# Cross-attention with a routed feed-forward layer: one inverse-root chain for two norms, and xh written earlier on VectorE

## The chip, the cores and the metric

The kernel runs on one core of a Trainium2 chip. The metric is the device time of one execution in microseconds (us); lower is better. The engines are TensorE (PE, with its weight loads shown apart as PEld), VectorE (DVE), ScalarE (ACT), GpSimd (POOL) and SyncE (SP). Each works through its own instruction stream in order, and they wait for one another on semaphores.

## The reference, cut to what matters

Input x is 8 x 512 x 256 (batches, tokens, channels), the context 8 x 64 x 256. There are 16 heads of 16 channels and two experts.

```python
# attention on layernorm(x); mask over the 64 keys
Q, K, V = norm(x) @ WQ + bQ, ctx @ WK + bK, ctx @ WV + bV
attn = softmax(where(mask == 0, -1e9, Qh @ Kh.T / sqrt(16)))
x = x + (attn @ Vh) @ WO + bO
# feed-forward on layernorm(x): one of two experts by token, and a shared one
xf = norm(x)
e = argmax(xf @ gate_w.T)
routed = relu(xf @ w1[e] + b1[e]) @ w2[e] + b2[e]
shared = relu(xf @ sw1 + sb1) @ sw2 + sb2
x = x + routed + shared
```

So there are two layer norms per batch. "Norm 1" stands ahead of the attention and "norm 2" ahead of the feed-forward layer. Each needs a mean and 1/sqrt(variance + eps) for each token.

## The kernel before, in words

A batch is 512 tokens, held as 4 groups (`TB` = 4) of 128 tokens, one token to a partition. The kernel's streams are written out by hand, one for each engine. What runs when is the order of the statements in each stream and the semaphore waits between them.

The eight batches go through a pipeline of two stages. `attention(b)` computes the attention of batch b, and interleaved with it the shared feed-forward work of batch f = b - 1. The first one (b = 0) and the last (b = 7) are written apart from the loop, which runs over b = 1 to 6. A second part, `routed`, follows and does the expert work on sorted tokens. The change doesn't touch it.

Matrix products that must be exact are split in a high part (fp32r, rounded by ScalarE) and a low part (the rest, by VectorE). That is why VectorE has steps called low: `hidden_split(f, c)`, c = 0 to 7, writes the low half `hl` of hidden chunk c; this text calls it "low c". Likewise `ffn_in_low` writes `x2l`, `queries_low` writes `xTl`, `z_low` writes `ZTl` and `project_q_low` writes `qTl`.

The work of norm 1 on VectorE is in three functions. `norm1_stats(b)` takes mean and variance of the four groups of X (4 BN_STATS, 4 BN_AGGR, into `mvA`). `norm1_root(b)` runs the inverse root on 4 columns. `norm1(b)` writes the normalised tokens `xh` (L628, four instructions of 128x256). Norm 2 has the same steps: `norm2_stats(b)` into `mvB`, then `norm2(b)`, which runs the inverse root and writes `row` (L698).

The inverse root (`inverse_root`, L594 to L604) is a chain of 11 tiny instructions: add eps, a first guess by integer arithmetic, and three Newton steps of three instructions. Each waits for the one before it. Its scratch `rv`, `rt` is shared by both norms.

In a loop batch the order on VectorE is: ... low 4, low 5, normalise 1, stats of norm 1 for b + 1, low 6, `slots(f)`, normalise 2, low 7, normalise 3, root of norm 1 for b + 1, `xh` of b + 1, `ZTl`, `xTl`, the shared output of two groups, `attended(b)` (adds the attention to X), stats of norm 2, `qTl`, root and `row` of norm 2, and then the masked maximum of the next batch.

On TensorE (lines L951 to L1100) the end of a loop batch reads: values of group 3, `down(f, 0)`, the transposes of Z (`z_T`, L1027, needs normalise 3), `down(f, 1)` (L1100), the transposes of `xh` of the next batch (`transposed_queries`, L951, needs `v_xh`), `project_out` (L1040, needs `ZTh` from ScalarE and `ZTl` from VectorE), `project_q` (L970), `down(f, 2)`, `scores(b + 1, 0)` (L990, needs `qTl` and the key blocks from GpSimd), `down(f, 3)`. The next batch then begins with the transposes of `row` (L1058).

GpSimd subtracts the maxima from the scores four times a batch (L341), copies token numbers into `row` (L347), issues four indirect DMAs that scatter the rows of batch f once `slots(f)` is written (L352), builds the key blocks of the next batch (L321 to L336), and adds the output bias to X of the next batch (L313, needs `v_xh`).

Of the kernel before, what the change touches and what calls it, by code (L numbers as in the profile page):

```python
# [23 lines left out]
P = 128  # L24


def attention_and_routed_ffn(nc, x, ctx, mask, WQ, bQ, WK, bK, WV, bV, WO, bO,
                             gate_w, w1, b1, w2, b2, sw1, sb1, sw2, sb2, out):
    B, S, C = x.shape
    KEYS = ctx.shape[1]  # L30
    H, D = 16, 16
    E, HID = w1.shape[0], w1.shape[3]
    KC = C // P
    TB = S // P
# [11 lines left out]
    EPS = 1e-5  # L46
# [13 lines left out]
    with es:  # L60
        def sb(name, shape, dt=F32):
            return es.enter_context(nc.sbuf_tensor(name, shape, dt))
# [90 lines left out]
        mvA, mvB = sb("mvA", [P, TB, 2]), sb("mvB", [P, TB, 2])  # L153
        rsA, rsB = sb("rsA", [P, TB]), sb("rsB", [P, TB])
        rv, rt = sb("rv", [P, TB]), sb("rt", [P, TB])
        mx = sb("mx", [P, 2, H])
        rec = sb("rec", [P, 2, H])
        gsc = sb("gsc", [P, TB])
# [429 lines left out]
        def _(dve):  # L588
            v = nc.vector

            def inverse_root(b, mv, rs, done):


                v.tensor_scalar(rv[:], mv[:, :, 1], EPS, None, ALU.add).then_inc(done, 1)  # L594
                dve.wait_ge(done, b * RSTEPS + 1)
                v.tensor_scalar(rs[:, :].bitcast(I32), rv[:, :].bitcast(I32), -0.5, float(0x5F3759DF),
                                ALU.mult, ALU.add).then_inc(done, 1)
                dve.wait_ge(done, b * RSTEPS + 2)
                for k in range(NEWTON):
                    v.tensor_tensor(rt[:], rs[:], rs[:], ALU.mult).then_inc(done, 1)  # L600
                    dve.wait_ge(done, b * RSTEPS + 3 * k + 3)
                    v.scalar_tensor_tensor(out=rt[:], in0=rt[:], scalar=-0.5, in1=rv[:], op0=ALU.mult, op1=ALU.mult).then_inc(done, 1)
                    dve.wait_ge(done, b * RSTEPS + 3 * k + 4)
                    v.scalar_tensor_tensor(out=rs[:], in0=rt[:], scalar=1.5, in1=rs[:], op0=ALU.add, op1=ALU.mult).then_inc(done, 1)  # L604
                    dve.wait_ge(done, b * RSTEPS + 3 * k + 5)

            def norm1_stats(b):
# [11 lines left out]

            def norm1_root(b):  # L620
                dve.wait_ge(s["v_mv1"], b + 1)
                inverse_root(b, mvA, rsA, s["v_rs1"])

            def norm1(b):
                if not isinstance(b, int) or b > 0:
# [52 lines left out]
            def norm2_stats(b):  # L678
# [48 lines left out]
            def ffn_in_low(f):  # L727
                for k in range(KC):
                    dve.wait_ge(s["a_x2h"], f * 2 + k + 1)
                    v.tensor_tensor(x2l[:, k, :], A[k], x2h[:, k, :].bitcast(F32), ALU.subtract).then_inc(s["v_x2l"], 1)  # L730

            def hidden_split(f, c, n=S):
                dve.wait_ge(s["a_hh"], f * 8 + c + 1)
                v.tensor_tensor(hl[:, c, 0:n], hf[:, c % 2, 0:n], hh[:, c, 0:n].bitcast(F32), ALU.subtract).then_inc(s["v_hl"], 1)  # L734
# [11 lines left out]
            def attention(b, first, last):  # L746
                f = b - 1
                if first:
                    masked_max(0, 0, True)
                    values_in(1)  # L750
                else:
                    ffn_in_low(f)
                masked_max(b, 1, first)
                if first:
                    values_in(2)
                    values_in(3)
                if not first:
                    hidden_split(f, 0)
                    hidden_split(f, 1)
                    gate(f)  # L760
                masked_max(b, 2, first)
                if not first:
                    hidden_split(f, 2)
                    choose(f)
                normalise(b, 0)
                if not first:
                    hidden_split(f, 3)
                masked_max(b, 3, first)
                if not first:
                    hidden_split(f, 4)  # L770
                    hidden_split(f, 5)
                normalise(b, 1)
                if not last:
                    norm1_stats(b + 1)
                if not first:
                    hidden_split(f, 6)
                    slots(f)
                    normalise(b, 2)
                if first:
                    norm1_root(1)  # L780
                    normalise(0, 2)
                    norm1(1)
                    normalise(0, 3)
                    dve.wait_ge(s["a_wqo"], 2)
                    v.tensor_tensor(wql[:], wq[:], wqh[:, :, :].bitcast(F32), ALU.subtract).then_inc(s["v_wqo"], 1)
                    v.tensor_tensor(wol[:], wo[:], woh[:, :, :].bitcast(F32), ALU.subtract).then_inc(s["v_wqo"], 1)
                    dve.wait_ge(s["p_wl"], 1)
                    queries_low(1)

                    for e in range(E):  # L790
                        dve.wait_ge(s["t_const"], e + 1)
                        v.tensor_tensor(crow[:, 1 - e, :], U[e][:, 0:C], crow_cur[:], ALU.add).then_inc(s["v_crow"], 1)
                    attended(0)
                    norm2_stats(0)
                    project_q_low(1)
                    norm2(0, True)
                    masked_max(1, 0, False)
                else:
# [6 lines left out]
                    if not last:  # L805
                        queries_low(b + 1)
                    shared_out(f, 0)
                    shared_out(f, 1)
                    attended(b)
                    norm2_stats(b)  # L810
                    if not last:
                        project_q_low(b + 1)
                    norm2(b, False)
                    shared_out(f, 2)
                    if not last:
                        masked_max(b + 1, 0, False)
                    shared_out(f, 3)


            for k in range(KC):  # L820
# [48 lines left out]
            attention(0, True, False)  # L869
            with dve.Fori(1, B - 1) as b:  # L870
                attention(b, False, False)
            attention(B - 1, False, True)
            ffn_in_low(B - 1)
            gate(B - 1)
            choose(B - 1)
# [416 lines left out]
```

## Time and profile before

| | |
|---|---|
| median of 3 runs | 647.97 us (645.12 to 648.34) |
| the profiled execution's own time | 648.92 us |
| its span | 647.1 us |
| PE busy | 605.2 us, 94% |
| DVE busy | 485.2 us, 75% |
| ACT busy | 316.8 us, 49% |
| POOL busy | 293.1 us, 45% |
| mean granted TensorE clock | 0.978 of full speed |

The rows are read as follows. In a row of the timeline the first number is the start in us from the span's start and the second the duration. Behind xN, in brackets, stands how long the engine sat idle ahead of it and what released it. Where a row holds several instructions, the duration runs from the first one's start to the last one's end. Back-to-back instructions overlap a little in these records, so the next row can start before this one's end. The six batches of the loop repeat with a period of 47.77 us, and most rows below are from one of them.

### The profile page before, as it was taken

The numbers are of one execution on the slowest core, as the hardware profiler recorded it, in microseconds if no ns is written. First come the engines' busy times: TensorE is split into PE (matmuls) and PEld (weight loads), VectorE is DVE, ScalarE is ACT, GpSimd is POOL, SyncE is SP. The second block draws the span as 40 slices with busy tenths as digits, with TensorE's granted clock in tenths as the row PEclk, the third lists the DMA queues.
The fourth block names the chain that finished last, engine by engine and source line by source line (L and its number), as shares of the span: only waits on it lengthen the run. The fifth ranks groups of instructions, "written<-read, shape, count | busy, mean of one in ns | idle before, by whom it ended". The sixth has DMA issues, their size and how long they took to land.

```text
span 647.1 us, 12180 instructions
## 1 busy us (share of the span) xinstructions
PE 605.2 (94%) x4204; PEld 537.5 (83%) x4204; DVE 485.2 (75%) x963; ACT 316.8 (49%) x477; POOL 293.1 (45%) x224
## 2 busy tenths in 40 slices
PE   5994799999999999999999999989999999999992
PEld 3784588888888888888888889688898899899892
DVE  4988898998898898898898885654657557457561
ACT  1361283273372372472472470639458557656650
POOL 3556136146136236236236231404665656657563
PEclk9996799999999999999999999989999999999997
DMA  8499300000000000000000000246552551552401
GB/s 288 173 259 196 118 2 34 34 0 33 32 0 33 32 0 33 32 0 33 32 0 33 32 2 34 93 144 229 204 184 92 215 203 52 212 211 91 185 21 37
DMA packets 25781, 58.85 MB, mean 91 GB/s; under 512 B 4704, under 2 KB 16992, under 8 KB 22944
## 3 DMA queue, kind: packets, MB, share of 16 engines
q1 hardware_dynamic: 19568, 44.77, 20.9%
q0 software_dynamic: 4896, 12.87, 5.6%
q10 hardware_dynamic: 1296, 0.93, 0.6%
q8 instruction: 12, 0.20, 0.1%
q14 instruction: 9, 0.07, 0.0%
HBM read 40.27 MB, written 17.60 MB: 89 GB/s over the span
## 4 chain that ended last, share of the span: by engine, by line
PE 48%; issue 20%; POOL 11%; DVE 9%; DMA 8%; ACT 1%; POOLq 1%; SPq 0%; DVEq 0%
PE ps L1080 14%; PE ps L1100 7%; PE ps L1018 6%; PE ps L990 4%; PE ps L1003 4%; PE ps L1040 4%; POOL out_dram L418 4%; DVE xh L628 3%; PE ps L970 3%; POOL shared_region L405 3%; POOL Zn L405 3%; DMA out_dram<-shared_region,ids_even 2%; DMA X<-in_x_dram 2%; PE ps L1058 2%; PE ps L951 1%
## 5 line engine op out<-in xcount | busy, mean ns | idle before, releaser
L734 DVE TENSOR_TENSOR hl<-hf,hh 128x512 fp32r<-128x512 f32 (+1 forms) x136 | 119.9, 890 | 77.5 <-ACT hh L491 77.5
L341 POOL TENSOR_TENSOR SC<-SC,mx 128x1024 f32<-128x1024 f32 x32 | 68.5, 2140 | 177.2 <-DVE mx L660 177.2
L490 ACT ACTIVATE hf<-ps,b_cur 128x512 f32<-128x512 f32 (+1 forms) x136 | 92.3, 679 | 102.7 <-PE ps L1080 89.8
L1100 PE MATMUL ps<-odd_w2h,hh 128*128 128x256 f32 x384 | 110.3, 287 | 0.0
L1100 PE MATMUL ps<-odd_w2l,hh 128*128 128x256 f32 x384 | 108.0, 281 | 0.0
L1100 PE MATMUL ps<-odd_w2h,hl 128*128 128x256 f32 x384 | 108.0, 281 | 0.0
L491 ACT ACTIVATE hh<-ps,b_cur 128x512 fp32r<-128x512 f32 (+1 forms) x136 | 91.9, 676 | 0.0
L1100 PEld LDWEIGHTS ps<-odd_w2h,hh 128*128 128x128 f32 x384 | 72.8, 190 | 1.2 <-ACT hh L491 0.2
L1100 PEld LDWEIGHTS ps<-odd_w2l,hh 128*128 128x128 f32 x384 | 72.7, 189 | 0.3
L1100 PEld LDWEIGHTS ps<-odd_w2h,hl 128*128 128x128 f32 x384 | 72.7, 189 | 0.0
L1080 PE MATMUL ps<-x2h,odd_w1h 128*128 128x512 f32 x192 | 65.4, 422 | 0.8 <-ACT x2h L480 0.8
L1018 PEld LDWEIGHTS ps<-vcur,PT 128*128 128x128 f32 x512 | 61.4, 192 | 2.5 <-ACT PT L470 0.5
L1080 PE MATMUL ps<-x2h,odd_w1l 128*128 128x512 f32 x192 | 60.8, 398 | 0.0
L1018 PE MATMUL ps<-vcur,PT 128*128 128x34 f32 x512 | 60.6, 274 | 0.0
L1080 PE MATMUL ps<-x2l,odd_w1h 128*128 128x512 f32 x192 | 60.3, 395 | 0.0
L352 POOL DMA_INDIRECT sorted_rows<-row,slot_i x32 | 34.8, 1087 | 44.2 <-DVE slot_i L723 36.9
L480 ACT ACTIVATE x2h<-ps 128x512 fp32r<-128x512 f32 x34 | 19.0, 617 | 62.0 <-PE ps L1058 62.0
L470 ACT ACTIVATE PT<-ps 128x512 f32<-128x512 f32 x64 | 35.0, 604 | 23.7 <-PE ps L1003 23.7
L1080 PEld LDWEIGHTS ps<-x2l,odd_w1h 128*128 128x128 f32 x192 | 36.3, 189 | 8.9
L1080 PEld LDWEIGHTS ps<-x2h,odd_w1l 128*128 128x128 f32 x192 | 36.3, 189 | 8.9
L1080 PEld LDWEIGHTS ps<-x2h,odd_w1h 128*128 128x128 f32 x192 | 32.2, 190 | 12.1 <-ACT hh L491 4.1
L1100 PE MATMUL ps<-even_w2h,hh 128*128 128x256 f32 x144 | 41.0, 285 | 0.5 <-DVE hl L734 0.4
(180 smaller groups left out, 1354.1 us busy)
## 6 DMA issues: line engine op xcount, KB each, us to landing
stage<-in_L_ffn_w_dram SPq DMA_DIRECT2D x18, 1024.0 KB, 5.8
sorted_rows<-fill SPq DMA_DIRECT2D x1, 4626.0 KB, 27.4
shared_region<-sorted_rows SPq DMA_DIRECT2D x9, 514.0 KB, 6.1
X<-in_x_dram SPq DMA_DIRECT2D x8, 512.0 KB, 4.2
resid<-X SPq DMA_DIRECT2D x8, 512.0 KB, 2.6
X<-in_L_ffn_w_dram SPq DMA_DIRECT2D x1, 2048.0 KB, 16.4
stage<-in_L_ffn_sw_dram SPq DMA_DIRECT2D x2, 1024.0 KB, 6.1
crow_cur<-crow SPq DMA_DIRECT2D x9, 128.0 KB, 2.0
```

Source lines behind the costliest of these rows:

```text
L341: g.tensor_tensor(sc, sc, mx[:, i % 2, :].unsqueeze(2).broadcast_to([P, H, KEYS]), ALU.subtract).then_inc(s["p_sub"], 1)
L352: g.indirect_dma_start(out=sorted_rows, out_offset=bass.IndirectOffsetOnAxis(ap=slot_i[:, j:j + 1], axis=0), in_=row[:, j, :], in_offset=N ...
L405: g.indirect_dma_start(out=rg[odd][:, j, :], out_offset=None, in_=resid, in_offset=bass.IndirectOffsetOnAxis(ap=ids[odd][:, j:j + 1], axis=0),
L418: g.indirect_dma_start(out=outf, out_offset=bass.IndirectOffsetOnAxis(ap=ids[odd][:, j:j + 1], axis=0), in_=rg[odd][:, j, :], in_offset=No ...
L470: a.activation(PT[:, 4 * hlf:4 * hlf + 4, :].rearrange("p a n -> p (a n)"), A[hlf], ACT.Copy).then_inc(s["a_PT"], 1)
L490: a.activation(hf[:, c % 2, 0:n], up_out, ACT.Relu, bias=b1_cur[:, c:c + 1]).then_inc(s["a_hf"], 1)
L491: a.activation(hh[:, c, 0:n], up_out, ACT.Relu, bias=b1_cur[:, c:c + 1]).then_inc(s["a_hh"], 1)
L734: v.tensor_tensor(hl[:, c, 0:n], hf[:, c % 2, 0:n], hh[:, c, 0:n].bitcast(F32), ALU.subtract).then_inc(s["v_hl"], 1)
L990: last = T.matmul(Sb[:, st, C * k:C * k + C], qq[q, k, P * i:P * i + P], kk[q, k, :, :].rearrange("p j n -> p (j n)"), start=(n == 0), sto ...
L1018: last = T.matmul(Zb[i % 2][:, ZW * r:ZW * r + ZW], PT[:, q, :], vcur[:, ZW * r:ZW * r + ZW], start=True, stop=True)
L1080: last = T.matmul(ps[:, up_bank(c, routed), 0:width], at[kind][:, k, P * c:P * c + P], xx[:, k, 0:width], start=(n == 0), stop=(n == 3 * K ...
L1100: last = T.matmul(banks[d % len(banks)][:, 0:C], hid[:, c, P * d:P * d + P], at[kind][:, c, :], start=(n == 0), stop=(n == 3 * HC - 1))
```

## The change

`mvA`/`mvB` and `rsA`/`rsB` become halves of one tile each, 8 columns wide (norm 2 in columns 0 to 3, norm 1 in 4 to 7). A new function `roots(b)` runs the inverse root once on all 8 columns: for norm 2 of batch b and for norm 1 of batch b + 2. The statistics of norm 1 are therefore taken one batch earlier, `norm1_stats(b + 2)` in batch b. The separate root of norm 1 leaves the loop. `xh` of batch b + 1, whose root is now there since the batch before, is written between low 5 and low 6, right behind normalise 1, and no longer behind normalise 3. Batch 0 has a function of its own, which gains `norm1_stats(2)` ahead of `attended(0)` and keeps the root of batch 1 on 4 columns. On VectorE the loop runs over b = 1 to 5, and batch 6 is written apart as batch 7 is. The other engines' streams are as before.

```diff
-            def inverse_root(b, mv, rs, done):
-                v.tensor_scalar(rv[:], mv[:, :, 1], EPS, None, ALU.add).then_inc(done, 1)
+            def inverse_root(b, part, done):
+                root, var, tmp = rs[:, part], rv[:, part], rt[:, part]
+                v.tensor_scalar(var, mv[:, part, 1], EPS, None, ALU.add).then_inc(done, 1)
...
+            def roots(b):
+                dve.wait_ge(s["v_mv2"], b + 1)
+                if not isinstance(b, int) or b < B - 2:
+                    dve.wait_ge(s["v_mv1"], b + 3)
+                inverse_root(b, slice(0, 2 * TB), s["v_rs2"])
+
             def norm2(b, first):
-                dve.wait_ge(s["v_mv2"], b + 1)
-                inverse_root(b, mvB, rsB, s["v_rs2"])
+                roots(b)
...
                 normalise(b, 1)
                 if not last:
-                    norm1_stats(b + 1)
-                if not first:
-                    hidden_split(f, 6)
-                    slots(f)
-                    normalise(b, 2)
...
-                    hidden_split(f, 7)
-                    normalise(b, 3)
-                    if not last:
-                        norm1_root(b + 1)
-                        norm1(b + 1)
-                    z_low(b)
+                    norm1(b + 1)
+                if ahead:
+                    norm1_stats(b + 2)
+                hidden_split(f, 6)
+                slots(f)
+                normalise(b, 2)
+                hidden_split(f, 7)
+                normalise(b, 3)
+                z_low(b)
```

First place, VectorE in a loop batch, from the last instruction of low 5 (`hl`) to low 6. `xh` is the tile of normalised tokens, `stA`, `mvA` and `mv` hold the statistics. Before:

```order
L734 TENSOR_TENSOR hl<-hf,hh 128x512
L665 RECIPROCAL rec<-ps 128x16
L667 TENSOR_TENSOR Zn<-ps,rec 128x256
...
L611 BN_STATS stA<-X 128x6
...
L617 BN_AGGR mvA<-stA 128x2 x4
...
L734 TENSOR_TENSOR hl<-hf,hh 128x512
```

After:

```order
L741 TENSOR_TENSOR hl<-hf,hh 128x512
L667 RECIPROCAL rec<-ps 128x16
L669 TENSOR_TENSOR Zn<-ps,rec 128x256
...
L630 TENSOR_SCALAR xh<-X,mv,rs 128x256
...
L613 BN_STATS stA<-X 128x6
...
L619 BN_AGGR mv<-stA 128x2 x4
...
L741 TENSOR_TENSOR hl<-hf,hh 128x512
```

The four writes of `xh` (one row of four is shown) now stand between normalise 1 and the statistics, all ahead of low 6.

Second place, VectorE in the same batch, from normalise 3 to `ZTl`, which TensorE's `project_out` needs. Before:

```order
L667 TENSOR_TENSOR Zn<-ps,rec 128x256
L594 TENSOR_SCALAR rv<-mvA 128x4
...
L596 TENSOR_SCALAR rsA<-rv 128x4
...
L604 SCALAR_TENSOR_TENSOR rsA<-rt,rsA 128x4
...
L628 TENSOR_SCALAR xh<-X,mvA,rsA 128x256 x4
...
L647 TENSOR_TENSOR ZTl<-ps,ZTh 128x512
```

After:

```order
L667 RECIPROCAL rec<-ps 128x16
L669 TENSOR_TENSOR Zn<-ps,rec 128x256
L648 ISA
L649 TENSOR_TENSOR ZTl<-ps,ZTh 128x512
L648 REGISTER_ALU
...
L638 TENSOR_TENSOR xTl<-ps,xTh 128x512
```

The 11 root instructions and the four writes of `xh` are gone from here, and only the wait for ScalarE (the ISA row) is left ahead of `ZTl`.

Third place, VectorE in batch 0, from the last `crow` to the root of norm 2. Before:

```order
L792 TENSOR_TENSOR crow<-ps,crow_cur 128x256 x2
L676 TENSOR_TENSOR X<-ps,X 128x512 x2
L682 BN_STATS stB<-X 128x6 x4
L688 BN_AGGR mvB<-stB 128x2 x4
L641 SCALAR_TENSOR_TENSOR qTl<-ps,bq_c,qTh 128x512 x2
L594 TENSOR_SCALAR rv<-mvB 128x4
```

After:

```order
L776 TENSOR_TENSOR crow<-ps,crow_cur 128x256 x2
L613 BN_STATS stA<-X 128x6 x4
L619 BN_AGGR mv<-stA 128x2 x4
L678 TENSOR_TENSOR X<-ps,X 128x512 x2
L684 BN_STATS stB<-X 128x6 x4
L690 BN_AGGR mv<-stB 128x2 x4
L643 SCALAR_TENSOR_TENSOR qTl<-ps,bq_c,qTh 128x512 x2
L596 TENSOR_SCALAR rv<-mv 128x8
```

The statistics of batch 2 stand ahead of `attended(0)`, and the root works on 8 columns.

## Rows read from the trace of the kernel before

**Rows 1.** The page, part 1: busy us, share of the span, instructions.

```profile
PE 605.2 (94%) x4204; PEld 537.5 (83%) x4204; DVE 485.2 (75%) x963; ACT 316.8 (49%) x477; POOL 293.1 (45%) x224
```

**Rows 2.** TensorE's waits, 115 to 345 us: total us, times, longest us.

```profile
PE ps L951 <- DVE xh L628: 4.2, 4, 1.1
```

**Rows 3.** Timeline of PE and of PEld, where the transposes of xh come up.

```profile
253.54 1.06 PE L951 MATMUL ps<-ident,xh 128*128 128x128 f32 x8 [1.04 <-DVE xh L628]
...
253.51 0.85 PEld L951 LDWEIGHTS ps<-ident,xh 128*128 128x128 f32 x8 [1.22 <-issue]
254.60 0.30 PEld L1040 LDWEIGHTS ps<-woh,ZTh 128*128 128x128 f32 x2 [0.24 <-issue]
```

**Rows 4.** Timeline of PEld at two other sets of eight transposes.

```profile
248.41 0.19 PEld L1100 LDWEIGHTS ps<-odd_w2h,hl 128*128 128x128 f32 x1
248.54 0.90 PEld L1027 LDWEIGHTS ps<-ident,Zn 128*128 128x128 f32 x8
249.41 0.19 PEld L1100 LDWEIGHTS ps<-odd_w2h,hh 128*128 128x128 f32 x1
...
220.38 0.19 PEld L990 LDWEIGHTS ps<-kbh,qTh 64*128 64x128 f32 x2 [0.17 <-issue]
```

**Rows 5.** Timeline of DVE in one loop batch, normalise 1 to ZTl.

```profile
240.67 1.40 DVE L611 BATCH_NORM_STATS2 stA<-X 128x6 f32 x4
...
242.46 0.66 DVE L734 TENSOR_TENSOR hl<-hf,hh 128x512 fp32r<-128x512 f32 x1
...
243.80 0.42 DVE L667 TENSOR_TENSOR Zn<-ps,rec 128x256 f32<-128x256 f32 x1
245.50 0.69 DVE L734 TENSOR_TENSOR hl<-hf,hh 128x512 fp32r<-128x512 f32 x1 [1.27 <-ACT hh L491]
...
246.73 0.26 DVE L594 TENSOR_SCALAR rv<-mvA 128x4 f32<-128x4 f32 x1
...
249.11 4.18 DVE L628 TENSOR_SCALAR xh<-X,mvA,rsA 128x256 f32 x4
253.21 1.27 DVE L647 TENSOR_TENSOR ZTl<-ps,ZTh 128x512 fp32r<-128x512 f32 x2
```

**Rows 6.** Timeline of ACT, the high half of Z in the same batch.

```profile
249.28 1.09 ACT L475 ACTIVATE ZTh<-ps 128x512 fp32r<-128x512 f32 x2 [3.81 <-PE ps L1027]
```

**Rows 7.** Timeline of DVE, the first xh instruction alone, one batch earlier.

```profile
201.34 1.67 DVE L628 TENSOR_SCALAR xh<-X,mvA,rsA 128x256 f32 x1
```

**Rows 8.** Timeline of POOL: beside rows 7, then beside rows 5.

```profile
201.80 1.05 POOL L321 TENSOR_TENSOR kblk<-kT,dmask 128x512 f32<-128x512 f32 x1
...
239.53 0.65 POOL L347 COPY row<-tok_i 128x4 int32 x1
244.36 1.03 POOL L352 DMA_INDIRECT sorted_rows<-row,slot_i  x1 [4.19 <-DVE slot_i L723]
...
252.67 0.48 POOL L336 COPY vcur<-vblk 128x272 f32 x1
```

**Rows 9.** Timeline of PE: transposes of Z, then scores of the next batch's group 0.

```profile
248.64 1.04 PE L1027 MATMUL ps<-ident,Zn 128*128 128x128 f32 x8
...
215.55 0.40 PE L990 MATMUL ps<-kbh,qTh 64*128 64x256 f32 x2
```

**Rows 10.** Timeline of DVE, norm 2's output and the masked maximum behind it.

```profile
216.53 1.38 DVE L698 TENSOR_SCALAR row<-X,mvB,rsB 128x256 f32 x4 [0.20 <-DVE rsB L604]
...
219.41 1.22 DVE L660 TENSOR_REDUCE mx<-SC 128x16 f32<-128x1024 f32 x1
```

**Rows 11.** Batch 0: DVE's attended(0), then PE at the transposes of row.

```profile
64.10 0.69 DVE L676 TENSOR_TENSOR X<-ps,X 128x512 f32<-128x512 f32 x1 [1.37 <-PE ps L1040]
65.76 0.69 DVE L676 TENSOR_TENSOR X<-ps,X 128x512 f32<-128x512 f32 x1 [0.96 <-PE ps L1040]
...
73.54 1.97 PE L1058 MATMUL ps<-ident,row 128*128 128x128 f32 x8 [2.40 <-DVE row L698]
```

**Rows 12.** Chain that ended last, batch 0: start us, us, what.

```profile
51.09 5.78 DVE xh L628 x4
```

More of the change, by code:

```diff
@@ L152, in attention_and_routed_ffn @@
         stA, stB = sb("stA", [P, TB, 6]), sb("stB", [P, TB, 6])
-        mvA, mvB = sb("mvA", [P, TB, 2]), sb("mvB", [P, TB, 2])
-        rsA, rsB = sb("rsA", [P, TB]), sb("rsB", [P, TB])
-        rv, rt = sb("rv", [P, TB]), sb("rt", [P, TB])
+        mv = sb("mv", [P, 2 * TB, 2])
+        rs = sb("rs", [P, 2 * TB])
+        rv, rt = sb("rv", [P, 2 * TB]), sb("rt", [P, 2 * TB])
+        mvA, mvB = mv[:, TB:2 * TB, :], mv[:, 0:TB, :]
+        rsA, rsB = rs[:, TB:2 * TB], rs[:, 0:TB]
         mx = sb("mx", [P, 2, H])
@@ L589, in _ @@
             v = nc.vector
-            def inverse_root(b, mv, rs, done):
-                v.tensor_scalar(rv[:], mv[:, :, 1], EPS, None, ALU.add).then_inc(done, 1)
+            def inverse_root(b, part, done):
+                root, var, tmp = rs[:, part], rv[:, part], rt[:, part]
+                v.tensor_scalar(var, mv[:, part, 1], EPS, None, ALU.add).then_inc(done, 1)
                 dve.wait_ge(done, b * RSTEPS + 1)
-                v.tensor_scalar(rs[:, :].bitcast(I32), rv[:, :].bitcast(I32), -0.5, float(0x5F3759DF),
+                v.tensor_scalar(root.bitcast(I32), var.bitcast(I32), -0.5, float(0x5F3759DF),
                                 ALU.mult, ALU.add).then_inc(done, 1)
@@ L599, in inverse_root @@
                 for k in range(NEWTON):
-                    v.tensor_tensor(rt[:], rs[:], rs[:], ALU.mult).then_inc(done, 1)
+                    v.tensor_tensor(tmp, root, root, ALU.mult).then_inc(done, 1)
                     dve.wait_ge(done, b * RSTEPS + 3 * k + 3)
-                    v.scalar_tensor_tensor(out=rt[:], in0=rt[:], scalar=-0.5, in1=rv[:], op0=ALU.mult, op1=ALU.mult).then_inc(done, 1)
+                    v.scalar_tensor_tensor(out=tmp, in0=tmp, scalar=-0.5, in1=var, op0=ALU.mult, op1=ALU.mult).then_inc(done, 1)
                     dve.wait_ge(done, b * RSTEPS + 3 * k + 4)
-                    v.scalar_tensor_tensor(out=rs[:], in0=rt[:], scalar=1.5, in1=rs[:], op0=ALU.add, op1=ALU.mult).then_inc(done, 1)
+                    v.scalar_tensor_tensor(out=root, in0=tmp, scalar=1.5, in1=root, op0=ALU.add, op1=ALU.mult).then_inc(done, 1)
                     dve.wait_ge(done, b * RSTEPS + 3 * k + 5)
@@ L621, in norm1_root @@
                 dve.wait_ge(s["v_mv1"], b + 1)
-                inverse_root(b, mvA, rsA, s["v_rs1"])
+                inverse_root(b, slice(TB, 2 * TB), s["v_rs1"])
             def norm1(b):
@@ L744, in split_low, with first_attention @@
                                 ALU.subtract).then_inc(s[f"v_w{kind}l"], 1)
-            def attention(b, first, last):
-                f = b - 1
[L748 to L756, printed above, removed]
-                if not first:
[L758 to L764, printed above, removed]
-                normalise(b, 0)
[L766 to L771, printed above, removed]
+            def first_attention():
+                masked_max(0, 0, True)
+                values_in(1)
+                masked_max(0, 1, True)
+                values_in(2)
+                values_in(3)
+                masked_max(0, 2, True)
+                normalise(0, 0)
+                masked_max(0, 3, True)
+                normalise(0, 1)
+                norm1_stats(1)
+                norm1_root(1)
+                normalise(0, 2)
+                norm1(1)
+                normalise(0, 3)
+                dve.wait_ge(s["a_wqo"], 2)
+                v.tensor_tensor(wql[:], wq[:], wqh[:, :, :].bitcast(F32), ALU.subtract).then_inc(s["v_wqo"], 1)
+                v.tensor_tensor(wol[:], wo[:], woh[:, :, :].bitcast(F32), ALU.subtract).then_inc(s["v_wqo"], 1)
+                dve.wait_ge(s["p_wl"], 1)
+                queries_low(1)
+                for e in range(E):
+                    dve.wait_ge(s["t_const"], e + 1)
+                    v.tensor_tensor(crow[:, 1 - e, :], U[e][:, 0:C], crow_cur[:], ALU.add).then_inc(s["v_crow"], 1)
+                norm1_stats(2)
+                attended(0)
+                norm2_stats(0)
+                project_q_low(1)
+                norm2(0, True)
+                masked_max(1, 0, False)
@@ new lines, in attention @@
+            def attention(b, last, ahead):
+                f = b - 1
+                ffn_in_low(f)
+                masked_max(b, 1, False)
+                hidden_split(f, 0)
+                hidden_split(f, 1)
+                gate(f)
+                masked_max(b, 2, False)
+                hidden_split(f, 2)
+                choose(f)
+                normalise(b, 0)
+                hidden_split(f, 3)
+                masked_max(b, 3, False)
+                hidden_split(f, 4)
+                hidden_split(f, 5)
@@ L772, in attention @@
                 normalise(b, 1)
                 if not last:
-                    norm1_stats(b + 1)
-                if not first:
-                    hidden_split(f, 6)
-                    slots(f)
-                    normalise(b, 2)
[L779 to L798, printed above, removed]
-                    hidden_split(f, 7)
-                    normalise(b, 3)
-                    if not last:
-                        norm1_root(b + 1)
-                        norm1(b + 1)
-                    z_low(b)
[L805 to L817, printed above, removed]
@@ new lines, in attention @@
+                    norm1(b + 1)
[7 more added lines that the diff above has]
+                z_low(b)
+                if not last:
+                    queries_low(b + 1)
+                shared_out(f, 0)
+                shared_out(f, 1)
+                attended(b)
+                norm2_stats(b)
+                if not last:
+                    project_q_low(b + 1)
@@ L820, in _ @@
+                norm2(b, False)
+                shared_out(f, 2)
+                if not last:
+                    masked_max(b + 1, 0, False)
+                shared_out(f, 3)
             for k in range(KC):
@@ L868, in _ @@
             dve.wait_ge(s["p_sel0"], 2)
[L869 to L872, printed above, removed]
+            first_attention()
+            with dve.Fori(1, B - 2) as b:
+                attention(b, False, True)
+            attention(B - 2, False, False)
+            attention(B - 1, True, False)
             ffn_in_low(B - 1)
```

## The prediction, made before the changed kernel had run

> **What bounds the kernel now.** I read the shares first. TensorE is busy 94% of the span, VectorE 75% [rows 1]. An engine at 94% gives back time only where it waits, so the next view is TensorE's own waits in the loop. Between 115 and 345 us there is one entry, the transposes of `xh` waiting for VectorE, four times, 1.1 us at the longest [rows 2]. So VectorE's speed matters at one place per batch, and the rest of its work is hidden.
>
> The third view is that place in time. In the batch that ends near 254 us TensorE has finished `down(f, 1)` and sits idle for 1.04 us, and its weight loads for 1.22 us, until `xh` is there [rows 3]. VectorE's rows say why. Normalise 3 is over at about 246.8. Then come the 11 root instructions of norm 1 (from 246.73 to 249.11, 2.38 us), then the four writes of `xh` (4.18 us), then `ZTl` [rows 5]. TensorE waits for the end of the second piece. `ZTl` follows at once and ends at 253.21 + 1.27 = 254.48, and `project_out`'s first weight load begins 0.12 us later, at 254.60 [rows 3, 5]. So `project_out` is held up by the same chain a second time.
>
> The 4.18 us are not the price of the work. Four writes of the same shape, `row` in norm 2, take 1.38 us [rows 10]. The first `xh` write, one batch earlier, takes 1.67 us alone, from 201.34 to 203.01, and GpSimd's multiplication for the key blocks ends at 201.80 + 1.05 = 202.85 [rows 7, 8]. The write finishes just after the GpSimd instruction does. I read it as held up by GpSimd's work on the key blocks, not as slow in itself.
>
> **The change part by part.** *1. Root and `xh` leave the place behind normalise 3.* That takes 2.38 + 4.10 us (start of the root to start of `ZTl`) off the path to `xh` and `ZTl`. What is late next there? ScalarE's high half of Z ends at 249.28 + 1.09 = 250.37 [rows 6], so `ZTl` can be done near 251.1, and `xh` is done long before. TensorE gets to the transposes of `xh` at about 252.3 (253.51 less 1.22 [rows 3]). Nothing is late: TensorE binds.
>
> What TensorE gains is measured at `project_out`'s first weight load, now at 254.60. Without a wait the transposes' first load comes at 252.29 (the idle time gone), at best 0.06 us earlier, since loads overlap that much (248.41 + 0.19 against 248.54), and at worst 0.17 us later, the gap that the queue leaves at the scores [rows 4]. From the first load of eight transposes to the load behind them it is 0.87 us with nothing to wait for (248.54 to 249.41 [rows 4]) and 1.09 us now (253.51 to 254.60 [rows 3]). So the load falls between 252.23 + 0.87 = 253.10 and 252.46 + 1.09 = 253.55. The gain is 1.05 to 1.50 us per batch. I take 1.3, a little above the middle, because `ZTl`'s late end explains most of the 0.24 us gap. It comes up six times (b = 1 to 6 prepare batches 2 to 7): **7.8 us**, with bounds 6.3 and 9.0.
>
> *2. `xh` goes between low 5 and low 6.* Does it take 1.4 or 4.1 us there? In that stretch GpSimd ends its copy at 239.53 + 0.65 = 240.18 and does nothing until 244.36, when `slots` releases it [rows 8]. `xh` would start at 240.67, where the statistics start now [rows 5]. It would run beside an idle GpSimd, as `row` does: 1.38 us, 1.30 to the start of the next instruction. Low 6 then starts at 240.67 + 1.30 + 1.79 (the statistics, 240.67 to 242.46) = 243.76. From low 6 to the earliest start of low 7 it is 1.69 us (242.46 to 243.80 + 0.35), so low 7 could start at 245.45. It now starts at 245.50 after an idle time of 1.27 us, waiting for ScalarE [rows 5]. The cover is just that idle time, and it is just enough. Normalise 3 stays at 246.8, and TensorE wants it at 248.54 [rows 4, 9], 1.7 us later. Cost: nothing; with that cover gone there are still 1.7 us.
>
> Two others wait for VectorE here. GpSimd's scatter moves back by the 1.30 us, and with it the key blocks: their last piece ends at 252.67 + 0.48 + 1.3 = 254.5 [rows 8]. They are wanted by the scores at 215.55 + 47.77 = 263.3 [rows 9], less the 1.3 gained. The slack is over 7 us. The bias on X of the next batch waits for `xh`; it no longer has to.
>
> The Trainium skill has a rule on this place ("SBUF — State Buffer", section "SBUF: two separate sides"): VectorE and GpSimd share one port pair under an exclusive lock, held for the whole instruction, and the loser blocks fully. The trace agrees where both are at work: a write of `xh` ends 0.16 us after a GpSimd instruction [rows 7, 8]. By that rule the new place is free and part 2 costs nothing; if the 4.18 us belonged to `xh` itself the result would be the second rival below.
>
> *3. The root on 8 columns.* It is the same 11 instructions. The four added columns have no row; the whole chain takes 2.38 us for 4 columns, mostly the same for any width this small. I bound the addition by 0 and by 0.2 us, and take 0.05. In the loop it is hidden: `row` ends at 217.91 and its transposes start at 219.31 (220.38 less 0.90 and the 0.17 gap), and the maximum that follows starts at 219.41, its operand written just before, which frees the scores' bank for 220.38 [rows 4, 10]. That is about a microsecond of slack at the tightest. In batch 0 TensorE does wait 2.40 us for `row` [rows 11], and once more after batch 7. Cost: 2 x 0.05 = **0.1 us**.
>
> *4. `norm1_stats(2)` in batch 0, ahead of `attended(0)`.* It costs 1.79 us, as in the loop [rows 5]. VectorE is idle for 1.37 us ahead of the first half and 0.96 us ahead of the second [rows 11]. The first half slips by 0.42 us, the second not at all, and the chain to `row` starts at the second: nothing. If that cover were gone the bound is 1.8 us, once.
>
> *5. Batch 6 written out.* On VectorE this changes no arithmetic. I bound it by -0.2 and 1 us and take 0, since batch 7 is written out already.
>
> Sum: 7.8 - 0.1 = **7.7 us**. Against the profiled execution's own 648.92 us (span 647.1 and 1.8 around it) this gives 641.2; that execution lies 0.95 us above the median of 647.97, which becomes **640.3**.
>
> **The rivals.**
> - *The gain is eaten at the next wait (hidden anyway).* TensorE is earlier by 1.3 us, but meets `row`, `qTl` or the freed bank later and waits there. For it: the slack there is only about 1 us. Against it: that VectorE work starts from `project_out`'s output, so it moves up with TensorE. If the VectorE queue moved up only half as far, the gain would shrink to 0.65 + what the slack covers. At 0.4 us per batch it is 2.4 us: 645.6.
> - *`xh` is as slow in the new place as in the old.* The statistics then start at 240.67 + 4.10, and normalise 3 ends at 245.46 + 4.10 = 249.56, where 245.46 is 240.67 + 1.79 + 1.69 + 1.31 (low 7 to the end of normalise 3, 245.50 to about 246.81). TensorE's transposes of Z wait until 249.65 instead of 248.54, 1.1 us lost against 1.3 gained. Six times 0.2 is 1.2 us: 646.8. For it: 4.18 us is what the rows show in all loop batches. Against it: GpSimd's empty stretch [rows 8].
> - *Slower than before: `xh` meets a long GpSimd instruction in the new place.* In batch 0 the four writes take 5.78 us [rows 12]. With 5.7 to the next start, normalise 3 ends at 251.16, and the transposes of Z wait 2.7 us, a net loss of 1.4 per batch: 8.4 us, 656.4. It breaks even with `xh` at 4.3 us and is slower by more than 0.5% from about 4.8. Against it: no GpSimd instruction of such a length comes up in a loop batch.
> - *The change doesn't do what it says.* The instruction order shows that it does.
>
> **How the numbers follow.** The forecast has 0.84, the eaten gain 0.06, the slow `xh` 0.06, the slower case 0.04. 0.5% is 3.2 us, about what a measurement of this kernel can tell from no change. The forecast lies with all its bounds (9.0 us and 0.2 more from part 5, or 6.3 us less 0.4 for part 3 and 1.0 for part 5) beyond it: 638.8 to 643.1. The runs before spread by 3 us, so I add a microsecond below, and a little above for the eaten gain: 637.9 to 643.6. Faster: 0.84 and a little from the eaten gain, 0.86. Same: 0.10. Slower: 0.04.
>
> **What the profile after would show.** TensorE's waits no longer list `xh` in the loop. The period of a loop batch falls from 47.77 to about 46.5 us. Four writes of `xh` take about 1.4 us. Low 7 still starts on ScalarE's release, or within 0.1 us of it. VectorE is idle for some 3 us between normalise 3 and `ZTl`. In batch 0 the wait ahead of the transposes of `row` stays at 2.4 us. The prediction is wrong if the transposes of Z (L1027) show a wait for `Zn`, if the period doesn't fall by at least 1 us, or if a wait for `row` or `qTl` appears in the loop.

## The result and the profile after

| | before | after |
|---|---|---|
| median | 648.15 us (645.12 to 649.1, 4 runs) | 638.3 us (637.66 to 638.78, 4 runs) |
| profiled execution, span | 648.92 us, 647.1 us | 638.78 us, 637.0 us |

The ratio is 0.9854, with a 95% interval of 0.9826 to 0.9883. The kernel is 9.8 us faster where 7.7 were forecast. The time lies in the range, near its lower end.

The page's first part (busy us, share of the span, instructions) answers to [rows 1]. TensorE has the same 4204 matmuls in a span that is 10.1 us shorter. VectorE has 66 instructions fewer (11 in each of six batches) and 28 us less busy time.

```profile
PE 601.9 (94%) x4204; PEld 537.1 (84%) x4204; DVE 457.6 (72%) x897; ACT 316.8 (50%) x477; POOL 289.9 (46%) x224
```

The list of TensorE's own waits in the loop, which [rows 2] showed with one entry, is empty between 112 and 340 us. At the transposes of `xh` the timeline of the weight loads (start us, us) now reads as follows; it answers to [rows 3]:

```profile
246.42 0.19 PEld L1106 LDWEIGHTS ps<-odd_w2h,hl 128*128 128x128 f32 x1
246.56 0.90 PEld L957 LDWEIGHTS ps<-ident,xh 128*128 128x128 f32 x8
247.42 0.30 PEld L1046 LDWEIGHTS ps<-woh,ZTh 128*128 128x128 f32 x2
```

The idle times of 1.22 and 0.24 us are gone. The transposes begin 0.14 us after the last load of `down(f, 1)`, and `project_out` begins 0.86 us behind them.

VectorE in the same batch, answering to [rows 5]:

```profile
234.67 0.42 DVE L669 TENSOR_TENSOR Zn<-ps,rec 128x256 f32<-128x256 f32 x1
235.01 1.37 DVE L630 TENSOR_SCALAR xh<-X,mv,rs 128x256 f32 x4
236.30 1.40 DVE L613 BATCH_NORM_STATS2 stA<-X 128x6 f32 x4
...
239.79 0.69 DVE L741 TENSOR_TENSOR hl<-hf,hh 128x512 fp32r<-128x512 f32 x1
...
240.68 0.42 DVE L669 TENSOR_TENSOR Zn<-ps,rec 128x256 f32<-128x256 f32 x1
244.19 1.29 DVE L649 TENSOR_TENSOR ZTl<-ps,ZTh 128x512 fp32r<-128x512 f32 x2 [3.09 <-ACT ZTh L477]
```

The four writes of `xh` take 1.37 us, where they took 4.18. Low 7 (239.79) starts without a wait, so the idle time ahead of it is used up, as worked out. Behind normalise 3 VectorE is idle for 3.09 us, until ScalarE has the high half of Z.

Where the time went shows in the first weight load of some landmarks, in us:

| first load of | before | after | difference |
|---|---|---|---|
| transposes of `xh` of batch 1 | 56.91 | 56.13 | -0.78 |
| transposes of `row`, batch 0 | 73.54 | 72.41 | -1.13 |
| the same, batch 1 | 123.77 | 121.01 | -2.76 |
| the same, batch 6 | 362.64 | 352.50 | -10.14 |
| the same, batch 7 | 405.07 | 395.02 | -10.05 |

From batch 1 to batch 6 the period falls from 47.77 to 46.30 us, 1.47 each: five times 1.47 is 7.4. The interval from batch 0 to batch 1 is 1.63 shorter. The other 1.13 us arise before the loop. Of them 0.78 stand ahead of anything that the change touches; in the traces of the kernels below that write `xh` of batch 1 as these two do (e1 to e5, a1), this landmark lies anywhere from 55.85 to 57.20 us. That much of the gain isn't the change's. Between the first and the last landmark the changed kernel is 9.27 us faster.

The clock has no part in the loop's gain: TensorE's granted clock is 1.00 from 120 to 345 us in both traces, the upper of its two levels (2.4 GHz). Behind the loop it does play a part. From the last landmark to the end of the span the two kernels take 242.03 and 241.98 us. No kernel of this document differs from another there. Still it is 240.2 to 240.5 us in four traces (e1, e2, e5, g2) and 241.9 to 242.3 in the other eight. In those eight the granted clock is at its lower level (1.2 GHz) for part of the time just behind TensorE's wait of 2.5 to 2.9 us for the sorted rows; in the four it stays at 1.00 behind a wait of 2.3 to 2.8 us. The view by stretches (stretch, its length, busy us of PE, PEld, DVE, ACT and POOL, mean granted clock, DMA share and GB/s) of the changed kernel, then of e1:

```profile
415.00:420.00 5.00, 2.41 (x17) 2.42 (x18) 2.93 (x4) 1.09 (x2) 0.19 (x1) 0.89 0.98 337
420.00:425.00 5.00, 5.00 (x36) 5.00 (x35) 2.83 (x3) 1.91 (x1) 0.00 (x0) 0.76 0.00 1
```

```profile
415.00:420.00 5.00, 3.40 (x29) 3.40 (x30) 2.58 (x4) 1.82 (x3) 0.19 (x1) 1.00 0.80 297
420.00:425.00 5.00, 5.00 (x37) 4.67 (x36) 2.96 (x3) 1.34 (x2) 0.00 (x0) 1.00 0.00 0
```

The clock missing in the first view, 0.11 and 0.24 of 5 us each, comes to 1.75 us, nearly the whole difference. What decides between the two is not shown. A difference of up to 2 us between two kernels can come from it alone, and is therefore read from the landmarks below.

### The profile page after: what moved, and what is told of

It is laid out like the page before. It is cut to its first block, busy times and chain, and to the rows that moved or that the text cites. A ratio compares the mean times of both kernels' runs of the same rounds, so it can differ in the third digit from the quotient of the medians.

```text
span 637.0 us, 12019 instructions
## 1 busy us (share of the span) xinstructions
PE 601.9 (94%) x4204; PEld 537.1 (84%) x4204; DVE 457.6 (72%) x897; ACT 316.8 (50%) x477; POOL 289.9 (46%) x224
## 4 chain that ended last, share of the span: by engine, by line
PE 86%; DMA 4%; DVE 4%; ACT 1%; issue 1%; POOL 1%; SPq 0%; POOLq 0%; ACTq 0%; DVEq 0%
PE ps L1086 28%; PE ps L1106 28%; PE ps L1024 8%; PE ps L996 4%; PE ps L1009 4%; PE ps L1046 4%; PE ps L976 3%; PE ps L1064 3%; DMA X<-in_x_dram 2%; PE ps L957 1%; PE ps L1033 1%; PE ps L1120 1%; DMA stage<-in_L_xattn_WK_dram 1%; DVE xh L630 1%; PE ps L1214 1%
## 5 line engine op out<-in xcount | busy, mean ns | idle before, releaser
L465 ACT ACTIVATE SC<-SC 128x1024 f32<-128x1024 f32 x32 | 34.2, 1069 | 15.0 <-POOL SC L343 14.9
```

What stands on the lines that cost most here:

```text
L465: a.activation(SC[:, i % 2, :], SC[:, i % 2, :], ACT.Exp).then_inc(s["a_exp"], 1)
```

## The experiments

All times are medians, and each ratio is against the kernel before on the same chip. e1 to e4 ran on one chip, e5, a1, g1 and g2 on a second, g3 and g4 on a third, so only the second group has the changed kernel (as a1) measured beside it.

**e1: the order of before, but GpSimd waits.** The prediction read the slow `xh` as held up by GpSimd. If so, it is enough to keep GpSimd away.

```diff
                 attention(b, False)
+                pool.wait_ge(s["v_xh"], b + 2)
                 keys_build(b + 1, False)
```

> The kernel before, with one wait added: in the loop GpSimd waits for xh of the next batch ahead of building the key blocks. The order on VectorE is that of before. Theory A (the four writes of xh are slow because each waits for a GpSimd instruction on the key blocks): xh falls from 4.18 to 1.4 to 1.9 us, it is done at about 250.7 in the frame of the kernel before, ahead of TensorE at 252.3, and nearly the whole gain of the changed kernel appears without its change: 1.3 to 1.5 us per batch, 8 to 9 us in all, about 639. For 5 of the 6 batches the wait is in the loop, and the sixth is in it too. Theory B (4.18 us belong to xh at that place): xh stays at 4.2 us, TensorE's wait stays, 648.

Measured: 637.3 us, ratio 0.986 (0.983 to 0.9891), the whole gain. The timelines of VectorE and GpSimd in one batch:

```profile
242.88 1.50 DVE L629 TENSOR_SCALAR xh<-X,mvA,rsA 128x256 f32 x4
244.29 1.27 DVE L648 TENSOR_TENSOR ZTl<-ps,ZTh 128x512 fp32r<-128x512 f32 x2
...
242.35 0.96 POOL L352 DMA_INDIRECT sorted_rows<-row,slot_i  x1 [0.30 <-issue]
244.70 1.03 POOL L321 TENSOR_TENSOR kblk<-kT,dmask 128x512 f32<-128x512 f32 x1 [1.39 <-DVE xh L629]
```

`xh` stands behind the whole root chain, as before, and takes 1.50 us. GpSimd gives up 1.39 us for it. The period is 46.26 us. So the cause of the 4.18 us is shown: it was GpSimd's work on the key blocks. One added wait has the same effect in the loop as the whole change. That the median lies below the changed kernel's proves nothing more, since the profiled execution of e1 has the short end described above.

**e2: the merged root, but `xh` late.**

```diff
-                if not last:
-                    norm1(b + 1)
-                if ahead:
-                    norm1_stats(b + 2)
                 hidden_split(f, 6)
...
                 normalise(b, 3)
+                if not last:
+                    norm1(b + 1)
                 z_low(b)
+                if ahead:
+                    norm1_stats(b + 2)
```

> The changed kernel with xh put back behind normalise 3 (and the statistics of norm 1 behind ZTl). The merged root stays, so only the 2.38 us of root are gone from that place. xh then starts at about 246.8 in the frame of the kernel before, beside GpSimd's indirect DMAs. Theory A1 (indirect DMAs don't hold up VectorE): xh takes 1.4 us, 638.5, the whole gain. A2 (each write waits for an issue to end): xh takes about 4 to 5 us, is done at 251.8 at the latest, still ahead of TensorE at 252.3; the gain stays within 1 us of that of the changed kernel. Rival (the place between low 5 and low 6 is what matters): 643 or more.

Measured: 639.05 us, ratio 0.9879 (0.9859 to 0.9899), period 46.30 us. The whole gain of the loop is there, and the rival falls. VectorE, then GpSimd's third and fourth indirect DMA and the first piece of the key blocks:

```profile
242.79 1.38 DVE L630 TENSOR_SCALAR xh<-X,mv,rs 128x256 f32 x4
...
242.48 0.96 POOL L354 DMA_INDIRECT sorted_rows<-row,slot_i  x1 [0.30 <-issue]
243.74 0.96 POOL L354 DMA_INDIRECT sorted_rows<-row,slot_i  x1 [0.30 <-issue]
244.71 1.06 POOL L323 TENSOR_TENSOR kblk<-kT,dmask 128x512 f32<-128x512 f32 x1
```

A1 holds: beside the issue of indirect DMAs `xh` takes its 1.38 us. With the root's 2.38 us gone, the four writes end at 244.17, ahead of the key blocks. So e1, e2 and the change are three ways to one end, and each alone suffices.

**e3: two roots of 4 columns.**

```diff
-                inverse_root(b, slice(0, 2 * TB), s["v_rs2"])
+                inverse_root(b, slice(0, TB), s["v_rs2"])
...
                 normalise(b, 3)
+                if ahead:
+                    norm1_root(b + 2)
                 z_low(b)
```

In batch 0 the second root stands behind `norm1_stats(2)`, ahead of `attended(0)`.

> The changed kernel, but with two inverse roots of 4 columns: norm 2 where it is, norm 1 of batch b + 2 between normalise 3 and ZTl, where VectorE is idle for 3.1 us. Theory: the joint chain on 8 columns saves nothing by itself once its time is off the path; the time stays within 0.5 us of the changed kernel's 638.3. Rival (fewer VectorE instructions are worth something): 11 more instructions in six batches, up to 2.3 us each, slower by 1 to 10 us.

Measured: 639.81 us, ratio 0.9889 (0.9869 to 0.991), 1.5 us above 638.3 and so outside the 0.5 us expected. In the loop the theory holds: the period is 46.29 us, and the root only takes from VectorE's idle time. In batch 0 my placing cost something. The list of TensorE's waits from 40 to 80 us, of this kernel and then of the changed one:

```profile
PE ps L997 <- DVE qTl L643: 2.8, 1, 2.8
PE ps L1065 <- DVE row L703: 2.4, 1, 2.4
```

```profile
PE ps L1064 <- DVE row L705: 2.4, 1, 2.4
PE ps L996 <- DVE qTl L643: 1.7, 1, 1.7
```

The wait for `qTl` is 1.1 us longer. From the transposes of `xh` of batch 1 to those of `row` of batch 7 this kernel takes 340.19 us, the changed kernel 338.89 (338.98 in a1), so the cost is 1.2 to 1.3 us, and all of it arises before the landmark of batch 1. Merging the roots is thus worth nothing in the loop. The microsecond in batch 0 is the price of a second root in that one place; whether another place there would be free is not shown.

**e4 and e5: how much room the middle has.** Unused statistics are put between `xh` and the real statistics, eight in e4 and four in e5. The expectations speak of five batches, but `pad(b)` also runs in batches 6 and 7 (56 such instructions in e4's trace). No real statistics follow there, and in e4 these two batches take 46.30 and 42.50 us, as long as in the changed kernel (46.30 and 42.52).

```diff
+            def pad(b):
+                dve.wait_ge(s["v_pad"], b)
+                for i in range(8):
+                    last = v.bn_stats(padded[:, i, :], X[:, bass.ds(b * TB + i % TB, 1), :].rearrange("p a c -> p (a c)"))
+                last.then_inc(s["v_pad"], 1)
...
                     norm1(b + 1)
+                pad(b)
```

> The changed kernel with eight more statistics instructions (0.35 us each, 2.8 us together, their result unused) behind xh in the loop's five batches. It measures the slack ahead of TensorE's transposes of Z, 1.6 us in the changed kernel's trace (normalise 3 ends at 241.10, the transposes' first weight load begins at 242.83). Theory: the transposes wait 1.1 to 1.2 us per batch, 5.6 us in all, 643.9. Rival (VectorE's middle is not on any path): no change, 638.3. Rival (delays there also reach TensorE through the hidden layer's low halves): more than 8 us.

> The changed kernel with four more statistics instructions (1.4 us) behind xh in five batches, their result unused. Theory (TensorE's transposes of Z leave a slack of 1.6 to 1.7 us, which eight of them overran by 0.9 us per batch): no change, within 0.5 us of the changed kernel, period 46.30. Rival (every delay there counts): 5 x 1.3 = 6.5 us slower.

Measured: e4 643.8 us, ratio 0.9952 (0.9935 to 0.9968); e5 638.9 us, ratio 0.986 (0.9835 to 0.9884), beside 638.87 for the changed kernel on the same chip. e4 ran on the chip of e1 to e3. In e5 the period is 46.29 us: four more statistics in the middle cost nothing. In e4 it is 47.17, 0.87 us more, and not 1.1 to 1.2. VectorE and the weight loads in one batch of e4:

```profile
238.82 2.71 DVE L630 BATCH_NORM_STATS2 padded<-X 128x6 f32 x8
241.44 1.40 DVE L614 BATCH_NORM_STATS2 stA<-X 128x6 f32 x4
...
244.92 0.68 DVE L748 TENSOR_TENSOR hl<-hf,hh 128x512 fp32r<-128x512 f32 x1
...
245.80 0.42 DVE L676 TENSOR_TENSOR Zn<-ps,rec 128x256 f32<-128x256 f32 x1
```

```profile
244.86 0.19 PEld L1115 LDWEIGHTS ps<-odd_w2h,hl 128*128 128x128 f32 x1
245.66 0.19 PEld L1115 LDWEIGHTS ps<-odd_w2h,hh 128*128 128x128 f32 x1 [0.60 <-DVE hl L748]
...
246.28 0.86 PEld L1042 LDWEIGHTS ps<-ident,Zn 128*128 128x128 f32 x8 [0.21 <-DVE Zn L676]
```

The eight instructions put off what follows by 241.44 - 238.82 = 2.62 us, not by 2.8. Less the 0.87 us this leaves 1.75 us of room, the 1.73 that the changed kernel's trace shows (242.83 - 241.10). So the expectation missed by the price of the padding and not by the room.

TensorE waits twice, first inside `down(f, 0)` for the low half of chunk 7 and then for `Zn`. The first wait is the longer, but it doesn't set the delay. `Zn` is ready at 246.22 whatever TensorE does before. Without the first wait the transposes would have come up at about 245.35 (244.86 and the 0.49 us that the changed kernel takes from the load ahead of chunk 7 to there), and waited 0.93 us for `Zn` instead of 0.21. In the changed kernel low 7 ends at 240.48 and chunk 7's first load comes at 242.46, which is 1.98 us of room, 0.25 more than `Zn` has.

The batches account for 4.0 us (the first of them lost only 0.5), and the spans of the two profiled executions are 4.1 us apart (641.1 and 637.0), so nothing is left to place there. That the median met the expected 643.9 is luck: it stands 5.5 us above 638.3, which wasn't measured beside it, and e4's profiled execution is the fastest of its five where the changed kernel's is the slowest of its four.

**a1: the changed kernel again, for comparison on one chip.**

> The changed kernel itself once more, so that the three beside it are compared with it on the same chip. 9 to 10 us below the kernel before; the ratio stays within 0.983 to 0.988.

Measured: 638.87 us, ratio 0.9856 (0.9834 to 0.9878).

**g1: the same cause in batch 0.** In the changed kernel TensorE still sits idle for 8.7 us in batch 0. Its VectorE and GpSimd timelines there show the first instruction of the root beside one long subtraction, and the four writes of `xh`, of which the third alone takes 4.58 us, beside the end of the key blocks and the other long subtraction:

```profile
42.77 3.67 DVE L596 TENSOR_SCALAR rv<-mv 128x4 f32<-128x4 f32 x1
...
50.23 5.85 DVE L630 TENSOR_SCALAR xh<-X,mv,rs 128x256 f32<-128x256 f32 x4
...
41.89 4.53 POOL L360 TENSOR_TENSOR odd_w1l<-stage,odd_w1h 128x2048 fp32r<-128x2048 f32 x1
...
51.07 4.53 POOL L360 TENSOR_TENSOR odd_w2l<-stage,odd_w2h 128x2048 fp32r<-128x2048 f32 x1
```

The instruction on four columns ends at 46.44, 0.02 us after the subtraction does.

```diff
                 if first:
+                    pool.wait_ge(s["v_xh"], 2)
                     shared_low("1", stage1)
```

> The changed kernel, and in batch 0 GpSimd waits for xh of batch 1 ahead of the first of its two long subtractions (4.53 us each, the low parts of the shared weights). In the changed kernel's trace the root's first instruction takes 3.67 us beside the first of them and xh takes 5.85 us beside the second, and TensorE sits idle for 8.7 us. Theory (both are held up by GpSimd, as in the loop): the root ends near 45.0, xh is written in 1.4 us by 47.2, TensorE's 8.7 us of idle time go; part comes back where VectorE waits for the long subtractions later. 5 to 8 us faster than the changed kernel, 631 to 634. Rival (the long subtractions only move their cost behind xh): within 1 us of the changed kernel.

Measured: 631.88 us, ratio 0.9744 (0.972 to 0.9768), 7.0 us below the changed kernel. The four writes of `xh` take 1.37 us, and the transposes of `xh` start at 47.76, not at 56.13:

```profile
43.27 0.17 DVE L597 TENSOR_SCALAR rv<-mv 128x4 f32<-128x4 f32 x1
...
46.09 1.37 DVE L631 TENSOR_SCALAR xh<-X,mv,rs 128x256 f32<-128x256 f32 x4
...
47.76 1.07 PE L958 MATMUL ps<-ident,xh 128*128 128x128 f32 x8
```

Part of these 8.4 us comes back, since TensorE now waits 4.9 us for `qTl`, where it was 1.7.

**g2: the statistics of batch 2 moved behind normalise 3 in batch 0.**

```diff
                 normalise(0, 3)
+                norm1_stats(2)
                 dve.wait_ge(s["a_wqo"], 2)
...
-                norm1_stats(2)
                 attended(0)
```

> g1, and the statistics of batch 2 moved in batch 0 from ahead of attended(0) to right behind normalise 3, where VectorE otherwise waits for GpSimd's first long subtraction. Theory: statistics with one input aren't held up by GpSimd (they kept 1.4 us wherever they stand), so they are free there and attended(0) comes up to 1.8 us earlier: 0.5 to 2 us faster than g1. Rival (attended(0) waits for TensorE anyway): the same as g1.

Measured: 631.74 us, ratio 0.9738 (0.9716 to 0.9759), the same as g1, so the expected 0.5 to 2 us didn't come. But the reason isn't the rival's: `attended(0)` runs without a wait. The timelines of VectorE and GpSimd:

```profile
49.17 1.40 DVE L614 BATCH_NORM_STATS2 stA<-X 128x6 f32<-128x256 f32 x4
...
61.42 2.27 DVE L599 TENSOR_SCALAR rs<-rv 128x8 int32<-128x8 int32 x1
...
48.11 4.55 POOL L360 TENSOR_TENSOR odd_w1l<-stage,odd_w1h 128x2048 fp32r<-128x2048 f32 x1 [5.11 <-DVE xh L631]
...
61.32 2.35 POOL L315 TENSOR_TENSOR X<-X,bo_b 128x1024 f32 x1
```

The statistics are free beside the long subtraction, as expected, and `qTl` is ready about 1.2 us earlier than in g1. Then an instruction of the root meets GpSimd's bias on X and is held up for 2.27 us. The gain is given back at the next meeting. When I wrote the expectation for g3 and g4 I put that hold-up down to the second long subtraction; the row shows that it was the bias.

**g3 and g4: two ways around the next meeting.** g3 does the second subtraction ahead of the key blocks, holds the bias back, and has VectorE write the low half of WO behind `row`; g4 cuts that subtraction in four.

```diff
+            shared_low("2", stage2)
             keys_build(1, False)
-            shared_low("2", stage2)
+            pool.wait_ge(s["v_row"], 4)
```

> g2, where the root of norm 2 in batch 0 lost what the statistics had won: its second instruction took 2.27 us beside GpSimd's second long subtraction. Here GpSimd does that subtraction ahead of the key blocks, and the bias on X of batch 1 waits for row; VectorE writes the low half of WO only behind row. Theory: the key blocks end near 61.2, the scores of batch 1 start there as before, the root runs beside short instructions only, row is ready at 64 to 65 and no longer at 66.9: 2 to 3 us faster than g2, 629. Rival (the short ones hold up as much together): the same as g2.

> g2 with GpSimd's second long subtraction cut in four of 128x512. If a VectorE instruction is held up until the GpSimd instruction in progress ends, and gets its turn then, the root's two held instructions wait at most 1.2 us each and not up to 4.5: the root ends about 1 us earlier, 0.5 to 1.5 us faster than g2. If GpSimd keeps the turn over all four pieces, the same as g2.

Measured: g3 630.31 us, ratio 0.9722 (0.9705 to 0.9738); g4 632.15 us, ratio 0.9751 (0.973 to 0.9771), beside 631.74 for g2. Both miss their expectations by the median. g4 shows no gain, since it doesn't touch the bias: the same root instruction is held up for 2.27 us and ends with the bias again.

```profile
60.62 2.27 DVE L607 TENSOR_SCALAR rs<-rv 128x8 int32<-128x8 int32 x1
...
60.52 2.34 POOL L315 TENSOR_TENSOR X<-X,bo_b 128x1024 f32 x1
```

The first instruction of the root starts at 59.69, 0.9 us before the cut subtraction is over, and so in its last piece, where the cut changes nothing. So g4 doesn't test what it was meant to: whether GpSimd gives up its turn between pieces stays open. In g3 the root meets one short piece, and `row` starts at 61.82 and not at 65.54 as in g2:

```profile
58.72 1.11 DVE L600 TENSOR_SCALAR rs<-rv 128x8 int32<-128x8 int32 x1
...
61.82 1.38 DVE L707 TENSOR_SCALAR row<-X,mv,rs 128x256 f32<-128x256 f32 x4
...
58.54 1.26 POOL L333 TENSOR_TENSOR kbl<-kblk,kbh 128x512 fp32r<-128x512 f32 x1
```

From the transposes of `xh` of batch 1 to those of `row` of batch 7 g3 takes 338.90 us and g2 341.68, which is 2.8 us less, as expected. The medians are only 1.4 us apart; of the two traces, g3's has the long end of 242.3 us and g2's the short one of 240.2. g3 is the fastest kernel of the study, 2.8% below the kernel before.

## Why the prediction was right, and where it was off

**What bounds the kernel** was read rightly. TensorE's one wait in the loop is gone, and no other has come in its place.

**Part 1, the size of the gain per batch, was too small:** 1.3 us taken, 1.47 measured, which is the upper end of its bounds (1.50). The step that failed is the choice between the bounds. I allowed up to 0.17 us for the queue ahead of the transposes, from the gap at the scores. The transposes begin 0.14 us after the load before them, which is the usual distance. I also left part of `project_out`'s gap of 0.24 us standing; all of it was the wait for `ZTl`. Over six batches these two are 6 x 0.17 = 1.0 us. The measured 9.27 us between the first and last landmark lie just above the 9.2 that all the upper bounds add up to. The remaining 1.1 us of the difference between 7.7 and 9.8 are the 0.78 us at the start and 0.5 us in batches 0 and 1, less 0.1 in the last batch and 0.1 net for the rest, which lies between these executions and the medians. From the transposes of `xh` to those of `row` in batch 0 it took 16.63 us before and 16.28 after, but also 16.37 in a1, 16.77 in e2 and 16.15 in e1, so this difference of 0.35 us isn't shown to be the change's.

**Part 2, the new place,** was right in its mechanism and in its numbers: 1.37 us for four writes, low 7 without a wait, and 1.7 us of room behind it, which e4 puts at 1.75. It didn't name a second reader, the low half of chunk 7 inside `down(f, 0)`; with 1.98 us of room that one doesn't bind.

**Part 3:** the root on 8 columns costs 0.20 us per instruction, as on 4. In batch 0 TensorE's wait for `row` is 2.45 us, where it was 2.40 [rows 11], the 0.05 us that the sum had. **Part 4** was right: the statistics in batch 0 cost nothing; the same place with 2.2 us more in it (e3) does cost. **Part 5** shows no cost: the interval from the landmark of batch 5 to that of batch 6, where batch 6 is written out, is 352.50 - 306.20 = 46.30 us.

**The rivals.** The gain isn't eaten at the next wait: TensorE's list in the loop is empty, and the period fell by all of the 1.47 us. The slow `xh` and the slower case both needed a GpSimd instruction in the new place, and there is none. The Trainium skill's rule ("SBUF — State Buffer", section "SBUF: two separate sides") of an exclusive lock held for a whole instruction agrees with e1 and with the rows of batch 0, where the held root instructions of the changed kernel and of g2 end within 0.03 us of a GpSimd instruction, and the held writes of `xh`, in the kernel before as in the changed one, within 0.16. That section of the Trainium skill also says that the instruction that starts first gets the ports. These rows don't bear that out: the write of [rows 7] starts at 201.34, 0.46 us ahead of the GpSimd instruction at 201.80 [rows 8], would be done in 0.40 us by itself, and still ends behind it.

What the prediction didn't see, though its rows 7 and 8 held it, is that the change was more than was needed. Since GpSimd caused 2.8 of the 6.5 us that stood ahead of `ZTl`, removing these 2.8 (e1) was enough to get ahead of TensorE. So was removing the root's 2.4 (e2), since the writes then end before GpSimd gets to the key blocks.

## What to carry to other kernels

When an instruction takes a multiple of what the same shape takes elsewhere, look at what GpSimd does in that very stretch before moving or thinning out VectorE's work. A single wait that lets VectorE go first can be worth as much as a new pipeline stage, if GpSimd has room. Check the next place where the two meet: in g2 it took back what the move had won, and only g3, which cleared that place as well, kept it. And when two kernels differ by a microsecond or two, compare landmarks inside their traces and the granted clock before trusting the medians.

## What the runs showed of the hardware

- In these rows each GpSimd instruction holds up one VectorE instruction. In the kernel before the first three writes of `xh` end at 203.01, 203.74 and 205.11 us. GpSimd's first three pieces of the key blocks end at 202.85, 203.59 and 204.97, each 0.14 to 0.16 us earlier. VectorE's timeline, then GpSimd's:

```profile
202.93 0.81 DVE L628 TENSOR_SCALAR xh<-X,mvA,rsA 128x256 f32 x1
...
203.66 1.45 DVE L628 TENSOR_SCALAR xh<-X,mvA,rsA 128x256 f32 x1
...
202.98 0.61 POOL L329 CAST kbh<-kblk 128x512 fp32r<-128x512 f32 x1
203.68 1.29 POOL L331 TENSOR_TENSOR kbl<-kblk,kbh 128x512 fp32r<-128x512 f32 x1
```

- Size doesn't protect: one instruction on four columns, 0.17 us alone, took 3.67 us. Two kinds were not held up: BATCH_NORM_STATS2 kept its 1.40 us for four beside a 4.55 us subtraction (g2), and `ZTl`, which reads PSUM and SBUF, its 1.27 us for two beside the key blocks (e1, against 1.29 with less beside it).
- The issue of indirect DMAs on GpSimd held VectorE up by nothing in e2 (1.38 us for four writes) and by at most 0.12 us in e1 (1.50).
- The hold-up seems to go both ways, in small, and there the order decides. In the changed kernel the first indirect DMA of a batch, issued while low 7 runs, takes 1.39 us; in the kernel before, where low 7 doesn't run beside it, 1.03. There the second, issued while low 7 runs, takes 1.32, against 0.96 for the two behind it. In e2 an issue that began 0.33 us before low 7 took 0.96.
